# The latent's statistics and norm read its matmul bank directly

## The chip, the core and the metric

The kernel runs as one program on one core of a Trainium2 chip. The core has a matmul engine (TensorE, written PE in the profile, its weight loads PEld), VectorE (DVE), ScalarE (ACT), GpSimd (POOL) and SyncE (SP, which here issues DMAs). Each engine has its own queue of instructions and runs them in order; the queues meet only through semaphores. TensorE writes its results into eight banks of PSUM, here called bank 0 to bank 7; DVE and ACT read them there; POOL works on SBUF only in this kernel. The metric is the time of the whole program on the device in microseconds (us), the median of three runs. Lower is better.

## The reference

The input is 16 sequences of 256 tokens with 128 features. Three layers follow one another: a feed-forward block (half added to the residual), multi-query attention, and the same feed-forward block again. A feed-forward block is a small causal attention over a latent (MLA), then a mixture of four experts of which each token takes one (MoE):

```python
def mla_attention(x, ...):
    q = (x @ Wq.T) ...                        # 16 heads of 8
    latent = layernorm(x @ Wdkv.T, ln_g, ln_b)  # 64 wide
    k = (latent @ Wuk.T) ...
    v = (latent @ Wuv.T) ...
    q, k = apply_rope(q), apply_rope(k)
    scores = q @ k.T / sqrt(8); causal mask; softmax
    return (attn @ v) @ Wo.T
def layernorm(x, g, b, eps=1e-05):
    mu = mean(x); var = mean((x - mu) ** 2)
    return (x - mu) * rsqrt(var + eps) * g + b
x = x + mla_attention(rmsnorm(x, norm1_w), ...)
x = x + moe(rmsnorm(x, norm2_w), ...)
```

The change concerns only `latent`: the mean and the variance of its 64 values for each token, and the normed latent.

## The kernel before

The program has five stages in a row: MLA of the first block (about the first 325 us), MoE, multi-query attention (MQA), MLA of the second block (to about 1037 us, its first steps run ahead inside the end of MQA), MoE. `mla_phase` builds both MLA stages; `base` is 0 in the first and 16 in the second, and shifts all semaphore counts.

An MLA stage is a software pipeline over the 16 sequences. `Program.run` goes through steps `i`, and each step has six slots `s`; every engine has a function `slot(i, s)` (L378, L472, L559, L739, L921) that says in what order it does which piece of work of which sequence: the scores of sequence `i + 1`, the shifted scores and exponentials of `i`, the latent of `i + 3`, the output and the routing of `i - 2` and `i - 3`. A sequence is 256 tokens, handled as `KT` = 2 tiles of 128 tokens on the partitions.

Three of the eight banks (0 to 2) are shared by 13 small products in a fixed order (`TURNS`, `BANK`, L169 to L175). Before a product writes its bank, `turn` (L768) waits for `S.taken` of the product that had the bank before it, which `before` (L202) finds. Bank 2 goes round as `wo`, `latent`, `latent_t`, `head_t`. Banks 3 and 4 hold plain scores, from which DVE takes row maxima (`maxima`, L674); TensorE writes the next slot's causal bounds into them (`causal_bounds`, L869) once the maxima are taken. Banks 5 and 6 hold shifted scores, of which ACT takes exponentials (L509); POOL masks them (`causal`, L433), and TensorE then multiplies them with the values (`value_products`, L903).

The way of one latent, in step `i` for sequence `i + 3`, by line:

- slot 2, PE: `latent` (L781), four matmuls into bank 2, 128 columns in all (2 tiles of 64); then `q` (L785) into bank 0.
- slot 2, DVE, `latent_stats` (L636): after the two maxima of slot 1 it copies the 128 columns from bank 2 to the tile `lat` (L639), waits for its own copy, takes `bn_stats` of each tile (L644) and `bn_aggr` (L648). Behind it stand `rotary_products` of q (L654, L655), from step 3 on `choose` (six small operations, L697 to L710), and the maxima of slot 2 (L674); then `row_stats` (L620) in slot 3.
- slot 2, POOL, `latent_factors` (L406): four operations (L409 to L414) that make the scale `lrs` and the shift `lshift`.
- slot 3, ACT, `norm_latents` (L524): two activations that read `lat` and write `latn` (L528), which counts `S.latn`.
- slot 4, PE: `latent_t` (L790) transposes `latn` into bank 2. It waits for `S.latn` of the same sequence (L788), besides the `S.taken["latent"]` that `turn` waits for.

Where the pipeline fills and empties, TensorE also runs products whose results nobody reads (`keep_busy`, L912).

Of the kernel before, what the change touches and what calls it, by code (L numbers as in the profile page):

```python
# [12 lines left out]
ACT = mybir.ActivationFunctionType  # L13
# [3 lines left out]
P = 128  # L17
NB, SEQ, D = 16, 256, 128
NT = NB * SEQ // P
KT = SEQ // P  # L20
MH, MD = 16, 8
HH = MH // 2
LAT = 64
# [178 lines left out]
def before(kind, b):  # L202

    bank = BANK[kind]
    line = [(k, i + off) for i in range(FIRST_STEP, LAST_STEP) for k, off in TURN_ORDER
            if BANK[k] == bank and 0 <= i + off < NB]
    at = line.index((kind, b))
    return line[at - 1] if at else None
# [63 lines left out]
def mla_phase(nc, T, S, base, moved=None, L=None, A=None):  # L272
# [3 lines left out]
    with tiles:  # L276
        def sb(name, shape, dt=F32):
            return tiles.enter_context(nc.sbuf_tensor(f"mla{base}_{name}", shape, dt))
# [5 lines left out]
        ratio = sb("ratio", [P, UN_RING, KT])  # L284
        un = sb("un", [P, UN_RING, KT, D])
        unT = sb("unT", [D, SEQ])
        lat = sb("lat", [P, KT, LAT])
        lst6 = sb("lst6", [P, KT, 6])
        lmv = sb("lmv", [P, KT, 2])
        lveps = sb("lveps", [P, KT])  # L290
        lrs = sb("lrs", [P, KT])
        latn = sb("latn", [P, KT, LAT])
# [10 lines left out]
        misc = {kind: banks[BANK[kind]] for kind, _ in TURN_ORDER}  # L303
# [21 lines left out]
        def n(b):  # L325

            return max(b + base + 1, 0)
# [172 lines left out]
        def scalar_program(act):  # L500
# [23 lines left out]
            def norm_latents(b):  # L524
                act.wait_ge(S.lat_rnorm, n(b))
                act.wait_ge(S.turn["latent_t"], n(b - 1))
                for k in range(KT):
                    ins = act.activation(latn[:, k, :], lat[:, k, :], ACT.Identity, scale=lrs[:, k:k + 1],  # L528
                                         bias=lshift[:, k:k + 1])
                ins.then_inc(S.latn, 1)  # L530

# [27 lines left out]
            def slot(i, s):  # L559
# [5 lines left out]
                if s == 3 and ok(i + 3):  # L565
                    norm_latents(i + 3)
# [44 lines left out]
        def vector_program(dve):  # L611
# [23 lines left out]

            def latent_stats(b):  # L636
                dve.wait_ge(S.turn["latent"], n(b))
                dve.wait_ge(S.latn, n(b - 1))
                dve.tensor_copy(lat[:, :, :], misc["latent"][:, 0:KT * LAT].rearrange("p (k c) -> p k c", k=KT))\  # L639
                    .then_inc(S.taken["latent"], 1)  # L640
                dve.wait_ge(S.taken["latent"], n(b))
                dve.wait_ge(S.lat_rnorm, n(b - 1))
                for k in range(KT):
                    ins = dve.bn_stats(lst6[:, k, :], lat[:, k, :])  # L644
                ins.then_inc(S.lat_bn, 1)
                dve.wait_ge(S.lat_bn, n(b))
                for k in range(KT):
                    ins = dve.bn_aggr(lmv[:, k, :], lst6[:, k, :])  # L648
                ins.then_inc(S.lat_stats, 1)
# [117 lines left out]
        def tensor_program(pe):  # L767
            def turn(kind, b):  # L768

                prev = before(kind, b)  # L770
                if prev:
                    pe.wait_ge(S.taken[prev[0]], n(prev[1]))
                bank = misc[kind]
                if kind == "un_t":
                    pe.wait_ge(S.un, n(b))
                    for k in range(KT):
                        ins = pe.transpose(bank[:, k * P:(k + 1) * P], un[:, b % UN_RING, k, :], T.ident[:, :])
                elif kind == "latent":
                    pe.wait_ge(S.taken["un_t"], n(b))
                    for k in range(KT):  # L780
                        ins = pe.matmul(bank[:, k * LAT:(k + 1) * LAT], unT[:, k * P:(k + 1) * P], T.wdkv[:, :],  # L781
                                        start=True, stop=True)
                elif kind == "q":
                    for half, w in enumerate((T.wq, T.wq_swap)):
                        ins = pe.matmul(bank[:, half * SEQ:(half + 1) * SEQ], w[:, :], unT[:, :],  # L785
                                        start=True, stop=True)
                elif kind == "latent_t":
                    pe.wait_ge(S.latn, n(b))  # L788
                    for k in range(KT):
                        ins = pe.transpose(bank[0:LAT, k * P:(k + 1) * P], latn[:, k, :], T.ident[:, :])  # L790
                elif kind == "k":
                    pe.wait_ge(S.taken["latent_t"], n(b))
                    for half, w in enumerate((T.wuk, T.wuk_swap)):
                        ins = pe.matmul(bank[:, half * SEQ:(half + 1) * SEQ], w[:, :], latT[:, b % 2, :],  # L794
                                        start=True, stop=True)
                elif kind == "v":
                    for k in range(KT):
                        ins = pe.matmul(bank[:, k * D:(k + 1) * D], latT[:, b % 2, k * P:(k + 1) * P], T.wuv[:, :],
                                        start=True, stop=True)
                elif kind == "gate_t":  # L800
                    pe.wait_ge(S.xn, n(b))
                    for k in range(KT):
                        ins = pe.transpose(bank[:, k * P:(k + 1) * P], rows[b % PLACED][:, k, ROW_XN:ROW_XN + D], T.ident[:, :])
                elif kind == "gate":
# [3 lines left out]
                    for k in range(KT):  # L808
                        ins = pe.matmul(bank[:, k * NE:(k + 1) * NE], xgT[:, k * P:(k + 1) * P], T.gate[:, :],
                                        start=True, stop=True)  # L810
                elif kind == "rank":
# [6 lines left out]
                    for k in range(KT):  # L818
                        ins = pe.matmul(total, T.ones_bf[:, :], onehot[:, k, :], start=False, stop=(k == KT - 1),
                                        skip_group_check=True)  # L820
                elif kind == "head_t":
                    for g in range(2):
                        pe.wait_ge(S.ov_taken[g], n(b))
                    for k in range(KT):
                        for g in range(2):
                            at = (k * 2 + g) * P
                            ins = pe.transpose(bank[:, at:at + P], ot[:, g, k * P:(k + 1) * P], T.ident[:, :])
                elif kind == "out_t":
                    pe.wait_ge(S.taken["head_t"], n(b))
                    for k in range(KT):  # L830
                        ins = pe.transpose(bank[:, k * P:(k + 1) * P],
                                           on[:, k * MH:(k + 1) * MH, :].rearrange("p h d -> p (h d)"), T.ident[:, :])
                elif kind == "wo":
                    pe.wait_ge(S.taken["out_t"], n(b))
                    for k in range(KT):
                        ins = pe.matmul(bank[:, k * D:(k + 1) * D], onT[:, k * P:(k + 1) * P], T.wo[:, :],
                                        start=True, stop=True)
                else:
                    for half in range(2):
                        pe.wait_ge(S.mx_done[half], nu(b, SLOTS - 1))  # L840
                    for k in range(KT):
                        ins = pe.transpose(bank[0:MH, k * P:(k + 1) * P], mx[b % 2][:, k, :], T.ident[:, :])
# [1009 lines left out]
def build(nc, A, out):  # L1852
    ctx = ExitStack()
    with ctx:
# [50 lines left out]
        with nc.Block("layers") as block:  # L1905
            phase = mla_phase(nc, T, mla, 0, L=L, A=A)
            for programs in phase:
                pass
            run_phase(block, programs, range(FIRST_STEP, LAST_STEP))
            moe_phase(nc, block, T, moe, 0, T.middle, mla.sorted)  # L1910
            phase = mla_phase(nc, T, mla, NB, moved=mqa.x)
            mqa_phase(nc, block, T, mqa, moe.stored, next(phase))
            for programs in phase:
                pass
            run_phase(block, programs, range(REST, LAST_STEP))
            moe_phase(nc, block, T, moe, 1, out.rearrange("b s d -> (b s) d"), mla.sorted)
# [16 lines left out]
```

## Time and profile before

| what | us |
|---|---|
| median of three runs | 1140.59 |
| the three runs | 1140.59, 1136.96, 1140.59 |
| the profiled execution | 1139.48 |
| its span from first to last instruction | 1137.8 |
| PE busy | 1078.6 (95%) |
| DVE busy | 795.4 (70%) |
| ACT busy | 681.2 (60%) |
| POOL busy | 634.6 (56%) |

The profile is of one execution; the span is from the start of its first instruction to the end of its last, and its device time is 1.68 us more. Busy shares are averages over all five stages. The granted clock of TensorE over the whole span was 0.981 of full speed. In the rows below a line number such as L674 is that of the kernel printed above, and `bank` stands for any of the PSUM banks.

### The profile page before, as it was taken

What the parts mean: (1) busy time and instruction counts of PE and PEld (TensorE: products, weight loads), DVE (VectorE), ACT (ScalarE), POOL (GpSimd) and SP (SyncE); (2) the same over time, 40 slices, a digit from 0 to 9 for tenths busy, and PEclk for the clock granted to TensorE, in tenths of its full rate; (3) what the DMA queues carried; (4) which work ended last, traced back from release to release, by engine and by line L of the source; (5) the groups of instructions that cost most, each with busy time, mean ns of one, the idle gap of its engine ahead of it and who ended that gap; (6) DMA issues with size and microseconds to landing.
All of it is one profiled execution on the core that took longest, in us unless ns stands there. A gap on an engine that the chain in (4) does not pass through costs nothing.

```text
span 1137.8 us, 28542 instructions
## 1 busy us (share of the span) xinstructions
PE 1078.6 (95%) x9513; PEld 740.0 (65%) x9513; DVE 795.4 (70%) x2362; ACT 681.2 (60%) x1893; POOL 634.6 (56%) x1206
## 2 busy tenths in 40 slices
PE   8999999999999998999999999789999999999995
PEld 4567677666557765777777776446666767655774
DVE  3778888886434436888888888377888888743443
ACT  4367776775612216888888888326777777661221
POOL 6578888885624551122222222647898888662554
PEclk9999999998999999999999999689999999999998
DMA  5443453342064622000000000132344234206461
GB/s 158 105 131 106 129 163 82 85 100 69 31 213 152 225 77 68 1 2 1 0 0 0 0 1 1 38 75 59 66 99 107 70 90 107 69 31 219 151 226 63
DMA packets 54155, 95.89 MB, mean 84 GB/s; under 512 B 5966, under 2 KB 38170, under 8 KB 54032
## 3 DMA queue, kind: packets, MB, share of 16 engines
q1 hardware_dynamic: 47120, 77.27, 25.0%
q0 software_dynamic: 6912, 17.06, 4.0%
q8 instruction: 68, 1.11, 0.4%
q14 instruction: 55, 0.45, 0.1%
HBM read 36.23 MB, written 25.03 MB: 54 GB/s over the span
## 4 chain that ended last, share of the span: by engine, by line
PE 69%; DVE 13%; issue 7%; ACT 4%; POOL 4%; DMA 2%; SPq 1%; ACTq 0%; DVEq 0%; POOLq 0%
PE bank L881 6%; PE bank L1294 6%; PE bank L1285 6%; PE bank L903 6%; PE bank L1713 5%; DVE mla_mx L674 5%; PE bank L869 5%; PE bank L1728 4%; PE bank L857 4%; PE bank L912 4%; PE bank L1697 3%; PE bank L794 3%; PE bank L1753 3%; ACT mqa_pr L1522 2%; PE bank L1719 2%
## 5 line engine op out<-in xcount | busy, mean ns | idle before, releaser
L509 ACT ACTIVATE mla_pr<-bank 128x512 f32<-128x512 f32 x384 | 208.3, 594 | 122.1 <-PE bank L857 121.7
L674 DVE TENSOR_REDUCE mla_mx<-bank 128x2 f32<-128x512 f32 (+1 forms) x384 | 246.6, 683 | 46.9 <-PE bank L881 43.0
L433 POOL TENSOR_SCALAR_AFFINE_SELECT mla_pr<-mla_pr 128x256 f32<-128x256 f32 (+1 forms) x384 | 179.0, 484 | 60.5 <-ACT mla_pr L509 54.5
L1522 ACT ACTIVATE mqa_pr<-bank,mqa_nmax 128x256 f32<-128x256 f32 x256 | 117.9, 482 | 0.6
L869 PE MATMUL bank<-neg,ident_bf 128*128 128x256 bf16 (+1 forms) x384 | 100.8, 314 | 15.3 <-DVE mla_mx L674 14.3
L881 PE MATMUL bank<-stack 60*128 60x256 f32 (+1 forms) x1024 | 108.2, 311 | 0.0
L1221 DVE TENSOR_SCALAR moe_h<-bank,moe_w 128x512 f32<-128x512 f32 x44 | 32.9, 748 | 99.6 <-PE bank L1285 99.6
L881 PEld LDWEIGHTS bank<-stack 60*128 60x128 f32 x1024 | 72.4, 188 | 45.0 <-issue 34.8
L1529 ACT ACTIVATE mqa_pt<-bank 128x512 f32<-128x512 f32 x128 | 78.0, 609 | 37.2 <-PE bank L1713 36.0
L903 PE MATMUL bank<-mla_pr,va 128*32 128x256 f32 (+1 forms) x2048 | 97.8, 332 | 2.6 <-POOL mla_pr L433 2.4
L857 PE MATMUL bank<-stack 62*128 62x256 f32 (+1 forms) x1024 | 92.3, 279 | 1.5 <-ACT mla_pr L509 1.5
L1294 PEld LDWEIGHTS bank<-moe_w,moe_h 128*128 128x128 f32 x640 | 79.3, 192 | 19.1 <-issue 19.1
L1154 ACT ACTIVATE moe_h<-bank,moe_w 128x512 f32<-128x512 f32 x44 | 30.2, 687 | 101.1 <-PE bank L1285 101.1
L1713 PE MATMUL bank<-ident,mqa_pr 128*128 128x128 f32 x512 | 83.5, 286 | 7.4 <-ACT mqa_pt L1529 6.3
L912 PE MATMUL bank<-neg,ident_bf 128*128 128x512 bf16 x336 | 86.3, 392 | 4.3 <-POOL neg L136 4.3
L462 POOL DMA_INDIRECT sorted_rows<-mla_rows,mla_pos x64 | 65.3, 1020 | 33.1 <-issue 33.1
L1285 PE MATMUL bank<-moe_xT,moe_w 128*128 128x512 f32 x176 | 82.6, 594 | 0.0
L1630 DVE TENSOR_SCALAR mqa_pr<-mqa_pr,mqa_recs 128x256 f32<-128x256 f32 x256 | 79.2, 352 | 4.5
L1617 DVE TENSOR_REDUCE mqa_nmax<-bank 128x2 f32<-128x512 f32 x128 | 81.5, 679 | 0.9 <-PE bank L1697 0.7
L903 PEld LDWEIGHTS bank<-mla_pr,va 128*32 128x32 f32 x2048 | 58.9, 110 | 34.9 <-issue 10.4
L1294 PE MATMUL bank<-moe_w,moe_h 128*128 128x128 f32 x640 | 81.2, 275 | 0.0
L1713 PEld LDWEIGHTS bank<-ident,mqa_pr 128*128 128x128 f32 x512 | 53.7, 141 | 41.5 <-issue 30.9
(201 smaller groups left out, 2321.3 us busy)
## 6 DMA issues: line engine op xcount, KB each, us to landing
stack<-mla_parts SPq DMA_DIRECT2D x128, 256.0 KB, 4.5
moe_rows<-sorted_rows SPq DMA_DIRECT2D x20, 784.0 KB, 4.8
moe_w<-in_experts SPq DMA_DIRECT2D x22, 578.0 KB, 5.8
sorted_rows<-spare SPq DMA_DIRECT2D x8, 784.0 KB, 3.9
X<-middle SPq DMA_DIRECT2D x3, 512.0 KB, 6.2
moe_rows<-sorted_rows SPq DMA_DIRECT2D x2, 528.0 KB, 5.1
sorted_rows<-mla_rows,mla_pos POOLq DMA_INDIRECT x64, 2.7
middle<-moe_o,moe_ids POOLq DMA_INDIRECT x44, 3.7
```

What stands on the lines that cost most here:

```text
L433: ins = pool.affine_select(out=view, in_=view, compare_op=ALU.is_ge, fill=0.0, base=0, pattern=[[0, heads], [1, P]], channel_multiplier=-1)
L509: act.activation(pr[:, 2 * v + half, :], st[half][:, :], ACT.Exp, scale=MSCALE)\
L674: dve.tensor_reduce(mx[b % 2][:, t, half * HH + h:half * HH + h + heads], heads_of(mxp[half], v), AX.X, ALU.max, negate=True).then_inc(S.m ...
L857: ins = pe.matmul(st[half][:, m * size:(m + 1) * size], keys(buf, half, SHIFTED_ROWS, h + m, t0, P), queries(buf, half, SHIFTED_ROWS, h + ...
L869: pe.matmul(heads_of(mxp[half], v)[:, :, t * P:(t + 1) * P], T.ident_bf[:, :], T.neg[:, 0:heads, :], start=True, stop=False, skip_group_ch ...
L881: ins = pe.matmul(mxp[half][:, m * size:(m + 1) * size], queries(buf, half, PLAIN_ROWS, h + m, t * P, P), keys(buf, half, PLAIN_ROWS, h + ...
L903: ins = pe.matmul(ov[2 * VW * m:2 * VW * (m + 1), kt * P:SEQ], va[b % VA_BUFS][:, block_at:block_at + 2 * VW], pr[:, 2 * v + half, at:at + ...
L912: pe.matmul(bank[:, :], T.ident_bf[:, :], T.neg[:, :, :], start=True, stop=True)
L1285: pe.matmul(hp[q][:, :], w[c % W_BUFS][:, W_IN + q * P:W_IN + (q + 1) * P], xT[buf][:, :], start=True, stop=True)\
L1294: ins = pe.matmul(yp[buf][:, k * D:(k + 1) * D], h[q][:, k * P:(k + 1) * P], w[c % W_BUFS][:, W_OUT + q * D:W_OUT + (q + 1) * D], start=(q ...
L1522: ins = act.activation(pr[:, h % PR4, t, :], sp_[p % 2][m][:, t * SEQ:(t + 1) * SEQ], ACT.Exp, bias=nmax[:, h, t:t + 1], accum_out=sums[:, ...
L1713: ins = pe.transpose(ptp[:, at:at + P], pr[:, h % PR4, t, kt * P:(kt + 1) * P], T.ident[:, :])
```

## The change

The tile `lat` goes. `bn_stats` on DVE and the norming activations on ACT read bank 2 themselves. DVE no longer copies, no longer waits for its copy, and no longer waits for the previous sequence's `latn`; its wait for the previous `lat_rnorm` stands ahead of `bn_aggr` and not ahead of `bn_stats`. `S.taken["latent"]` is no longer counted: `turn` waits for `S.latn` where the bank was the latent's before.

```diff
-        lat = sb("lat", [P, KT, LAT])
...
-                    ins = act.activation(latn[:, k, :], lat[:, k, :], ACT.Identity, scale=lrs[:, k:k + 1],
+                    ins = act.activation(latn[:, k, :], misc["latent"][:, k * LAT:(k + 1) * LAT], ACT.Identity, scale=lrs[:, k:k + 1],
                                          bias=lshift[:, k:k + 1])
...
             def latent_stats(b):
                 dve.wait_ge(S.turn["latent"], n(b))
-                dve.wait_ge(S.latn, n(b - 1))
-                dve.tensor_copy(lat[:, :, :], misc["latent"][:, 0:KT * LAT].rearrange("p (k c) -> p k c", k=KT))\
-                    .then_inc(S.taken["latent"], 1)
-                dve.wait_ge(S.taken["latent"], n(b))
-                dve.wait_ge(S.lat_rnorm, n(b - 1))
                 for k in range(KT):
-                    ins = dve.bn_stats(lst6[:, k, :], lat[:, k, :])
+                    ins = dve.bn_stats(lst6[:, k, :], misc["latent"][:, k * LAT:(k + 1) * LAT])
                 ins.then_inc(S.lat_bn, 1)
                 dve.wait_ge(S.lat_bn, n(b))
+                dve.wait_ge(S.lat_rnorm, n(b - 1))
...
                 prev = before(kind, b)
-                if prev:
+                if prev and prev[0] == "latent":
+                    pe.wait_ge(S.latn, n(prev[1]))
+                elif prev:
                     pe.wait_ge(S.taken[prev[0]], n(prev[1]))
```

## Rows read from the trace of the kernel before

**Rows 1.** The page, part 4: shares of the chain that ended last, by engine.
```profile
PE 69%; DVE 13%; issue 7%; ACT 4%; POOL 4%; DMA 2%; SPq 1%; ACTq 0%; DVEq 0%; POOLq 0%
```

**Rows 2.** PE's waits, 97 to 253 us: who for whom, us, times, longest.
```profile
PE bank L869 <- DVE mla_mx L674: 2.2, 10, 0.3
```

**Rows 3.** The same view, 811 to 966 us.
```profile
PE bank L869 <- DVE mla_mx L674: 2.1, 10, 0.2
```

**Rows 4.** Timeline of DVE in one step: start, us, engine, line, operation.
```profile
195.87 0.68 DVE L674 TENSOR_REDUCE mla_mx<-bank 128x2 f32<-128x512 f32 x1
196.47 0.28 DVE L639 COPY mla_lat<-bank 128x128 f32<-128x128 f32 x1
196.78 0.35 DVE L644 BATCH_NORM_STATS2 mla_lst<-mla_lat 128x6 f32<-128x64 f32 x2
...
199.08 1.28 DVE L674 TENSOR_REDUCE mla_mx<-bank 128x4 f32<-128x512 f32 x2
```

**Rows 5.** Timeline of PE in the same step; idle time and its releaser in brackets.
```profile
194.35 0.44 PE L869 MATMUL bank<-neg,ident_bf 128*128 128x256 bf16 x2
194.72 0.51 PE L881 MATMUL bank<-stack 60*128 60x256 f32 x4
...
199.93 0.27 PE L869 MATMUL bank<-neg,ident_bf 128*128 128x256 bf16 x1
200.41 0.28 PE L869 MATMUL bank<-neg,ident_bf 128*128 128x256 bf16 x1 [0.21 <-DVE mla_mx L674]
200.63 0.39 PE L881 MATMUL bank<-stack 60*128 60x256 f32 x2
...
207.16 0.42 PE L903 MATMUL bank<-mla_pr,va 128*32 128x256 f32 x4
```

**Rows 6.** Timeline of POOL in the same step.
```profile
205.50 1.23 POOL L433 TENSOR_SCALAR_AFFINE_SELECT mla_pr<-mla_pr 128x512 f32<-128x512 f32 x2
```

**Rows 7.** Timeline of ACT in the same step.
```profile
200.11 0.41 ACT L543 ACTIVATE mla_rows<-X 128x256 f32<-128x256 f32 x1
200.42 0.38 ACT L522 ACTIVATE mla_ot<-bank 128x256 f32<-128x256 f32 x1
...
201.40 1.09 ACT L509 ACTIVATE mla_pr<-bank 128x512 f32<-128x512 f32 x2 [0.30 <-PE bank L857]
```

**Rows 8.** The chain that ended last, 0 to 60 us: start, us, what.
```profile
49.93 0.21 DVE mla_lat L639
...
57.69 1.19 POOL mla_pr L433 x2
...
59.02 1.02 PE bank L903 x13
```

**Rows 9.** The same chain, 729 to 743 us.
```profile
729.74 0.30 DVE mla_lat L639
```

**Rows 10.** Timeline of DVE in step 1, where it has no routing work yet.
```profile
66.08 0.41 DVE L655 TENSOR_TENSOR mla_t_sin<-bank,latent_weights 128x256 f32<-128x256 f32 x1
66.62 0.69 DVE L674 TENSOR_REDUCE mla_mx<-bank 128x4 f32<-128x512 f32 x1
```

**Rows 11.** DVE by line, whole span: busy us, mean ns | idle before.
```profile
L674 DVE TENSOR_REDUCE mla_mx<-bank 128x2 f32<-128x512 f32 (+1 forms) x384 | 246.6, 683 | 46.9 <-PE bank L881 43.0
...
L1627 DVE RECIPROCAL mqa_recs<-mqa_sums 128x2 f32<-128x2 f32 x128 | 21.1, 165 | 24.5 <-ACT mqa_pr L1522 18.7
...
L687 DVE SCALAR_TENSOR_TENSOR mla_rows<-mla_un,mla_ratio,bank 128x128 f32<-128x128 f32 x64 | 18.8, 330 | 12.7 <-PE bank L836 12.7
L620 DVE BATCH_NORM_STATS2 mla_st<-X 128x6 f32<-128x128 f32 x64 | 15.2, 278 | 1.8 <-DMA latent_rows<-in_latent_rows 1.2 <-DMA X<-in_x 0.5
...
L644 DVE BATCH_NORM_STATS2 mla_lst<-mla_lat 128x6 f32<-128x64 f32 x64 | 11.3, 219 | 1.1
L661 DVE RECIPROCAL mla_rec<-bank 128x32 f32<-128x32 f32 x32 | 11.2, 349 | 5.2 <-PE bank L827 4.9
...
L639 DVE COPY mla_lat<-bank 128x128 f32<-128x128 f32 x32 | 9.0, 282 | 8.3 <-PE bank L781 8.3
```

## The prediction

> **What bounds the kernel now.** I began with the chain that ended last. TensorE holds 69% of it, DVE 13%, ACT and POOL 4% each [rows 1]. So a saving on DVE is worth something only where PE stands waiting for DVE, and the next view is the list of PE's waits, taken over the middle of each MLA stage, where the pipeline is full. In 97 to 253 us it has a single row: the causal bounds (L869) wait for the maxima (L674), ten times, 2.2 us in all [rows 2]. In 811 to 966 us it is the same row again, ten times, 2.1 us [rows 3]. That is one wait in each of steps 3 to 12 of each stage, 20 in the program. The reader should see how regular this is: one place in the code, not scatter.
>
> Then the timelines of one such step. DVE ends the maxima of slot 1, copies the latent at 196.47, starts `bn_stats` at 196.78, and works on without a pause (rotation, the routing choice) until the maxima of slot 2, 199.08 to 200.36 [rows 4]. PE issues the first causal bound of slot 3 at 199.93; the second can only start at 200.41, 0.05 after the second maximum ends [rows 4, 5]. The copy is therefore on the path that sets the length of the step: DVE runs it between two PE releases and is the last to be ready.
>
> **What the change does, and what each part costs.** There are 32 latents, 16 for each stage.
>
> *The copy.* From the start of the copy to the start of `bn_stats` is 196.78 − 196.47 = 0.31 us: the copy's 0.28, and the wait for its own completion [rows 4]. Without it `bn_stats` can start where the copy did, since it then waits for the same semaphore of PE. DVE gains 0.31 for each latent, before the price of the new source.
>
> *`bn_stats` out of a bank.* The trace has none. The nearest rows: the copy reads 128 columns of a bank in 282 ns; `bn_stats` on 128 columns of SBUF takes 278, on 64 columns 219 [rows 11]. Same size, other source, other operation: 4 ns apart. A second line: the maxima read 512 columns of a bank in 683 ns; between 128 columns (282, the copy) and 512 that is 1.04 ns a column, so 64 columns would take 282 − 64 × 1.04 = 215. I take 219, so no change. The low bound is 215. A dearer row is L687, which reads 128 columns of a bank in 330, 52 more than `bn_stats` at that size, though it has two more operands [rows 11]. The farthest row is the reciprocal of 32 scattered bank columns, 349 ns against 165 for 2 columns of SBUF: 184 / 30 = 6.1 ns a column [rows 11]. At that rate 64 columns would take 165 + 62 × 6.1 = 543 ns. Between these I take the value of the copy, because it reads this very bank in this very order.
>
> The Trainium skill speaks against the change here: Perfetto Trace Analysis, section Optimizing Scalar/DVE Operations, puts the overhead of a DVE operation at about 60 ns on SBUF and about 125 on PSUM. By the Trainium skill's figures, as an estimate, two `bn_stats` would give back 0.13 of the 0.31. The copy's row, which is no dearer than `bn_stats` of SBUF at the same size, does not show this difference.
>
> *The norm on ACT out of the bank.* ACT reads 256 columns of SBUF in 0.41 and of a bank in 0.38 [rows 7]. So the two activations should gain 0.03 each at best; the low bound of the gain is nothing, and a loss would have to come from a source that is faster in every row I can compare. I count zero, for ACT is not what PE waits for here.
>
> *Waits.* The wait for `latn` of the previous sequence and the moved wait for `lat_rnorm` are for work of a step ago. On PE the wait for `taken["latent"]` becomes one for `latn`; the only product that follows `latent` in bank 2 is `latent_t`, which already waited for the same `latn` at L788. The bank is held no longer than before and nothing is queued behind a new wait. All of this costs nothing, and its cover is not other work but the order of the bank.
>
> *What PE can take of the 0.31.* Where nothing holds it up, PE goes from its first causal bound to the next scores in 194.72 − 194.35 = 0.37; in the place that waits it takes 200.63 − 199.93 = 0.70 [rows 5]. So PE could be 0.33 earlier, more than the 0.21 that the row shows as idle, because the shown idle time begins only at the modelled end of the first matmul. Next I looked at who is late then. ACT has 0.30 of idle time ahead of the next exponentials, all of it waiting for PE [rows 7]. POOL ends the masks of this step at 205.50 + 1.23 = 206.73, and PE takes the masked tile at 207.16 [rows 5, 6]. In a place where PE does wait for that mask, it starts 59.02 − (57.69 + 1.19) = 0.14 after the mask's end [rows 8]. So POOL leaves 207.16 − 206.73 − 0.14 = 0.29. POOL's masks follow its other work and don't come earlier. The smallest of 0.31, 0.33, 0.30 and 0.29 is 0.29: the step gets shorter by that, and POOL's mask is what is late next, by a hair.
>
> *The other twelve latents.* In steps −1, 1 and 2 of each stage DVE has no routing work and waits for PE anyway: it is done with the rotation at 66.49 and starts the maxima at 66.62 [rows 10]. The copy's time only makes that pause longer: six latents, nothing gained. In step 0 the chain goes through the copy and on through POOL to the masks for which PE waits at 59.02 [rows 8]. There the gain is between 0 and 0.31; I take 0.2, since ACT's exponentials, which POOL also needs, move only as far as PE does: twice 0.2. The second latent of the second stage, run while MQA empties, has its copy in the chain too, and no cover behind it [rows 9]: 0.3. The remaining three stand behind fillers, POOL's set-up or MQA's work on ACT: nothing.
>
> **The sum.** 20 × 0.29 = 5.8, plus 0.4, plus 0.3: 6.5 us. From the profiled execution's 1139.48 that gives 1133.0. The median shown is 1.1 above that execution and the fastest run 2.5 below; with the same shift the runs after would lie between 1130.5 and 1134.1. I take 1133.0. It is 0.57% off the profiled time; 0.5%, about what a measurement of this kernel can tell from no change, is 5.7 us, so the forecast lies only just on the side of faster.
>
> **The rivals.**
>
> *The read is dearer out of a bank.* At 52 ns more for each `bn_stats` (L687's excess) the step gains 0.31 − 0.10 = 0.21, so 20 × 0.21 + 0.3 + 0.2 = 4.7: 1134.8. Against it: the copy's row. For it: L687's row. The Trainium skill's Perfetto Trace Analysis, in the section named above, is on this side too; by its figures, as an estimate, the gain would be 0.18 a step, some 4.0 us, and about 1135.5.
>
> *Another engine takes the gain.* POOL's mask has only 0.29 to give, and ACT 0.30. If POOL's chain slips by 0.14, as it would if it waits once more for an exponential behind the shortened part, the step gains 0.15: 20 × 0.15 + 0.7 = 3.7, 1135.8. For it: ACT, POOL and PE have 0.30, 0.29 and 0.33 to give, all within 0.04 of one another. Against it: POOL still pauses for ACT once in each step and catches up there.
>
> *The change does nothing for the time.* DVE is freed, but PE is held at the same place by something that the wait's row hides behind DVE. Then it stays at 1139.5, give or take a run's spread. Against it: the second bound starts 0.05 after the maximum, so DVE is what it waits for [rows 4, 5].
>
> *Slower.* `bn_stats` reads the bank at the reciprocal's rate: 543 in place of 219, two of them 0.65 more, less 0.31: DVE ends 0.34 later in each step. 20 × 0.34 = 6.8; the six steps with a pause of 0.13 lose 0.21 each, 1.3; the other three 0.34 each, 1.0: 9.1 us, 1148.6. It turns from gain to loss at 219 + 155 = 374 ns for one `bn_stats`. Against it: the reciprocal's columns lie 16 apart and its own arithmetic may be what is slow, while the latent's columns lie side by side and the copy reads them at full rate.
>
> **How the numbers follow.** Forecast 0.54, dearer read 0.17, another engine 0.13, nothing 0.09, slower 0.07. The low end, 1130, is the forecast counted from the fastest run shown, with half a microsecond for PE's full 0.33 a step. The high end, 1138, takes in the dearer read and the engine that takes over, with a run's spread above them; what is left out is most of "nothing" and all of "slower". Faster by over 0.5%: three quarters of the forecast and a little of the next two, where a spread between runs of 3.6 us helps, 0.46. Slower by over 0.5%: 0.07. Within 0.5%: the rest, 0.47.
>
> **What would show it.** Right: no copy row; `bn_stats` from `bank` at 210 to 230 ns; the rows of PE's waits for L674 in both windows gone or under 0.5 us; in their place small waits of L903 for POOL, under 0.1 each; ACT's pause ahead of L509 down from 0.30 to almost nothing. Wrong: `bn_stats` at 270 or more (dearer read); L903 waiting 0.1 or more in each step (POOL); or the wait at L869 still ten times 0.2 with a maximum that ends earlier (nothing).

## The result, and the profile after

The changed kernel takes 1134.72 us (median of 22 runs, 1132.59 to 1139.54); the kernel before, run beside it, 1140.95 (22 runs, 1135.84 to 1148.43). The ratio is 0.995, 95% interval 0.9939 to 0.9962. In a second set it was 1134.6 against 1140.28 (6 and 23 runs), 0.9943 (0.9922 to 0.9965). So it is faster by 5.7 to 6.2 us. The forecast was 1133.0, in 1130 to 1138, with a gain of 6.5. The total came out right. The largest term of the sum did not, and something that the prediction never named made up for it.

The profiled execution took 1133.58 us, its span is 1131.9. First the page's part 4, the chain by engine, to set beside [rows 1]:

```profile
PE 74%; DVE 10%; issue 5%; ACT 4%; POOL 4%; DMA 2%; SPq 1%; ACTq 0%; POOLq 0%; DVEq 0%
```

DVE's share fell from 13 to 10%, and PE took it up. Next the groups of DVE by line (busy us, mean ns | idle before, releasers), against [rows 11]:

```profile
L669 DVE TENSOR_REDUCE mla_mx<-bank 128x2 f32<-128x512 f32 (+1 forms) x384 | 246.4, 682 | 45.3 <-PE bank L878 41.7
...
L649 DVE TENSOR_TENSOR mla_t_cos<-bank,latent_weights 128x256 f32<-128x256 f32 x64 | 27.0, 423 | 26.3 <-PE bank L791 20.0 <-PE bank L782 4.3 <-issue 0.3
...
L638 DVE BATCH_NORM_STATS2 mla_lst<-bank 128x6 f32<-128x64 f32 x64 | 11.3, 217 | 9.4 <-PE bank L778 9.4
```

`bn_stats` out of the bank takes 217 ns, where it took 219 out of SBUF: the new source costs nothing. The new thing is in the row of L649, the first product of the rotation: 4.3 us of its idle time end with PE's L782, the products of q (2.2 in the trace of before).

PE's waits in steps 3 to 12, first stage (97 to 253 us) and second (805 to 961), against [rows 2, 3]:

```profile
PE bank L866 <- DVE mla_mx L669: 0.4, 2, 0.2
PE bank L866 <- DVE mla_mx L669: 0.4, 2, 0.3
```

In the first window ten pauses, 2.2 us together, have become two, 0.4 us together; the second is the same (2.1 before). ACT's norm, out of the bank:

```profile
L527 ACT ACTIVATE mla_latn<-bank,mla_lshift,mla_lrs 128x64 f32<-128x64 f32 x64 | 22.5, 409 | 20.0 <-POOL mla_lshift L413 20.0
```

It was 436 ns out of the tile: 27 ns less for each.

**How long a step is.** I measure a step from PE's first latent product of one sequence to that of the next, and take the mean over the nine distances between latents 6 and 15, which run in steps 3 to 12. Before, these products start at 95.93 and 245.28 us in stage one, 809.29 and 958.53 in stage two: 16.59 and 16.58 us a step. After: 94.62 and 242.69, 804.62 and 952.64: 16.45 and 16.45. A steady step is shorter by 0.14 us, not by the predicted 0.29. Three of these eighteen distances are longer than the others in the changed kernel (16.54 to 16.63; the rest lie near 16.42); I don't know why.

**Why 0.14.** The timeline of DVE in such a step, after (start, us), against [rows 4]:

```profile
193.02 1.29 DVE L669 TENSOR_REDUCE mla_mx<-bank 128x2 f32<-128x512 f32 x2 [0.29 <-PE bank L878]
194.23 0.35 DVE L638 BATCH_NORM_STATS2 mla_lst<-bank 128x6 f32<-128x64 f32 x2
194.61 0.25 DVE L643 BATCH_NORM_AGGREGATE mla_lmv<-mla_lst 128x2 f32<-128x6 f32 x2
194.93 0.42 DVE L649 TENSOR_TENSOR mla_t_cos<-bank,latent_weights 128x256 f32<-128x256 f32 x1
```

and of PE:

```profile
193.31 0.66 PE L778 MATMUL bank<-latent_weights,mla_unT 128*128 128x64 f32 x4
193.81 1.08 PE L782 MATMUL bank<-mla_unT,latent_weights 128*128 128x256 f32 x4
```

q's products end at 193.81 + 1.08 = 194.89; the rotation starts 0.04 later. `bn_aggr` had ended at 194.86, so DVE now stands for q. The same place in the kernel before, PE first, then DVE (rows not among those ahead of the prediction):

```profile
196.05 1.08 PE L785 MATMUL bank<-mla_unT,latent_weights 128*128 128x256 f32 x4
```

```profile
197.17 0.25 DVE L648 BATCH_NORM_AGGREGATE mla_lmv<-mla_lst 128x2 f32<-128x6 f32 x2
197.34 0.39 DVE L654 TENSOR_TENSOR mla_t_cos<-bank,latent_weights 128x256 f32<-128x256 f32 x1
```

There q's products ended at 197.13 and could release the rotation at 197.17; it began at 197.34. So q had 0.17 to spare, and this was the shortest of all the slacks on the path. It could be read before the change, from two timelines that I had open. I read DVE's as "works on without a pause" and didn't ask what each of its instructions was released by.

That DVE is still late shows a little further on in the same step, on PE, though the view of the waits has no row for it:

```profile
197.69 0.60 PE L866 MATMUL bank<-neg,ident_bf 128*128 128x256 bf16 x2
198.22 0.51 PE L878 MATMUL bank<-stack 60*128 60x256 f32 x4
```

From the first causal bound to the next scores PE takes 198.22 − 197.69 = 0.53. It was 0.70 before, and is 0.37 where nothing holds PE up [rows 5]. So 0.17 of the 0.33 is gone and 0.16 is left; it lies ahead of the modelled end of the first matmul, where no idle time is shown.

**Where the 5.9 us between the two traces lie.** I compared the start of each PE instruction in the two traces. After is ahead by 1.05 us at the transposes of the first latent (15.91 against 16.97; in the other traces they start between 16.05 and 16.79, in no clear order of the kernels, so this is mostly the start-up of the one execution), by 0.26 more through step 0, by 1.45 through the steady steps of stage one, by 2.7 between 277 and 285, by 1.3 at the first expert's rows. It loses 2.3 by the hand-over from MQA to stage two and gains 1.45 in stage two. The terms that belong to the changed steps are 0.26 + 1.45 + 1.45 = 3.2. The stretch at 277 to 285 us, before and then after (the columns are busy us and instructions of PE, PEld, DVE, ACT, POOL; then the granted clock, DMA's share, GB/s):

```profile
277.00:285.00 8.00, 7.33 (x61) 4.20 (x61) 4.16 (x12) 3.75 (x12) 2.94 (x6) 0.57 0.01 5
```

```profile
277.00:285.00 8.00, 7.04 (x103) 4.59 (x95) 5.69 (x14) 5.35 (x13) 4.45 (x11) 1.00 0.01 2
```

In before's profiled execution TensorE was granted its lower level, 1.2 GHz, for most of this stretch, and got through 61 matmuls where the other got through 103. That is no work of the change's: the changed kernel's second trace, after_again, has such a stretch at the same place:

```profile
277.00:291.00 14.00, 13.14 (x128) 8.42 (x120) 7.35 (x20) 7.51 (x18) 7.51 (x15) 0.76 0.09 31
```

It explains this pair of traces. It doesn't explain two medians. So two questions went to the chip: is q's product really what took half of the step's gain, and where do the other 3 us of the median come from?

### The profile page after: what moved, and what is told of

The parts are those of the page before. It is cut to its first block, busy times and chain, and to the rows that moved or that the text cites. A ratio compares the mean times of both kernels' runs of the same rounds, so it can differ in the third digit from the quotient of the medians.

```text
span 1131.9 us, 28478 instructions
## 1 busy us (share of the span) xinstructions
PE 1074.0 (95%) x9513; PEld 738.1 (65%) x9513; DVE 789.2 (70%) x2330; ACT 679.3 (60%) x1893; POOL 634.5 (56%) x1206
## 4 chain that ended last, share of the span: by engine, by line
PE 74%; DVE 10%; issue 5%; ACT 4%; POOL 4%; DMA 2%; SPq 1%; ACTq 0%; POOLq 0%; DVEq 0%
PE bank L878 7%; PE bank L1291 6%; PE bank L1282 6%; PE bank L900 6%; PE bank L1710 5%; PE bank L866 5%; PE bank L854 4%; DVE mla_mx L669 4%; PE bank L1725 4%; PE bank L909 4%; PE bank L1694 3%; PE bank L791 3%; PE bank L782 3%; PE bank L1750 3%; ACT mqa_pr L1519 2%
```

## The experiments

The table has all kernels but the changed one. "Steady step" is the mean distance just defined, in stage one and two (in three_copies's second stage it holds a stretch at the lower clock). The last column counts runs above 1139.55 us, the slowest run of fill_step0; I chose that level after I had seen the times. Of the 120 runs of the kernel before that stand beside other kernels, 80 are above it; of the changed kernel's 28, none. The kernel before, run beside these kernels, had a median of 1141.42 (29 runs, beside before_again, choose_first, copy_later and three_copies), 1140.28 (23, beside act_only and before_filled), 1140.26 (33, beside choose_again, late_only, early_only and fill_step0) and 1140.67 (13, beside late_filled). The ratio is that of the record; it isn't the quotient of the medians, and where the times are spread unevenly the two differ (late_only: 0.9992 and 0.9972).

| kernel | median, us (runs) | ratio to before, 95% | steady step | above 1139.55 |
|---|---|---|---|---|
| before_again | 1140.9 (12) | 0.9995 (0.9977 to 1.0014) | 16.59, 16.57 | 8 |
| act_only | 1140.66 (12) | 0.9988 (0.9971 to 1.0005) | 16.60, 16.58 | 7 |
| choose_first | 1133.94 (12) | 0.995 (0.9928 to 0.9972) | 16.30, 16.30 | 2 |
| choose_again | 1133.28 (10) | 0.9952 (0.9935 to 0.997) | 16.32, 16.32 | 0 |
| copy_later | 1137.21 (12) | 0.998 (0.9957 to 1.0003) | 16.48, 16.43 | 4 |
| three_copies | 1158.36 (6) | 1.0154 (1.0131 to 1.0177) | 16.97, 17.30 | 6 |
| before_filled | 1141.7 (12) | 1.0011 (0.9996 to 1.0026) | 16.59, 16.58 | 10 |
| late_only | 1137.04 (12) | 0.9992 (0.9969 to 1.0014) | 16.42, 16.42 | 1 |
| early_only | 1137.45 (12) | 0.9988 (0.997 to 1.0006) | 16.58, 16.58 | 4 |
| fill_step0 | 1138.13 (12) | 0.9983 (0.9967 to 1.0) | 16.60, 16.58 | 0 |
| late_filled | 1135.23 (8) | 0.9957 (0.9939 to 0.9974) | 16.42, 16.42 | 0 |

### DVE's order behind the statistics: choose_first, choose_again

```
 if s == 2 and ok(i + 3):
     latent_stats(i + 3)
-    rotary_products("q", 0, i + 3)
 if s == 2 and ok(i - 3):
...
     choose(i - 3)
+if s == 2 and ok(i + 3):
+    rotary_products("q", 0, i + 3)
```

> The changed kernel, with DVE's routing choice put ahead of the rotation of q. Theory: in the changed kernel DVE gains only 0.16 of the copy's 0.31 us a step, since its rotation then waits for TensorE's product q (t_cos starts 0.04 after the last q matmul). With the choice between them that wait is covered: the steps 3 to 12 of both stages get 0.10 to 0.15 shorter, until POOL's mask or TensorE itself is late; 2 to 3 us below the changed kernel, ratio to the kernel before 0.992 to 0.994. Rival 1 (POOL's mask already limits the changed kernel's steps): no step gets shorter, TensorE's waits for POOL's masks at the value products grow to about 0.1 in each step, ratio 0.995. Rival 2 (q's rotated sum on POOL comes late because the rotation now starts 0.7 later): POOL's chain is pushed and the step grows, ratio 0.996 to 1.000.

> The changed kernel with DVE's choice of the expert ahead of the rotation of q instead of behind it, so that DVE doesn't stand before q's products. Theory: steady steps at 16.30 us, 0.15 below the changed kernel's 16.45 and 0.29 below the kernel before's 16.59; 20 such steps make 3 us less than the changed kernel, a ratio of 0.992 to the kernel before if both spend as long at the lower clock. Rival, that the steady steps' gain is eaten by more time at the lower clock: the changed kernel's 0.9945.

The same step on DVE in choose_first:

```profile
194.20 0.35 DVE L638 BATCH_NORM_STATS2 mla_lst<-bank 128x6 f32<-128x64 f32 x2
194.59 0.25 DVE L643 BATCH_NORM_AGGREGATE mla_lmv<-mla_lst 128x2 f32<-128x6 f32 x2
194.75 0.13 DVE L692 TENSOR_TENSOR mla_lg<-bank,spread 128x8 f32<-128x8 f32 x1
...
195.82 0.42 DVE L649 TENSOR_TENSOR mla_t_cos<-bank,latent_weights 128x256 f32<-128x256 f32 x1
```

The choice starts 0.16 after `bn_aggr`'s start, where the rotation needed 0.32 in the changed kernel, and the rotation finds q long done. The steady step is 16.30 and 16.30: 0.29 below the kernel before, the very figure of the prediction, and 0.15 below the changed kernel. PE has no wait left in either window that the view lists, and here it isn't a hidden one either:

```profile
197.66 0.44 PE L867 MATMUL bank<-neg,ident_bf 128*128 128x256 bf16 x2
198.03 0.50 PE L879 MATMUL bank<-stack 60*128 60x256 f32 x4
```

From the first bound to the scores it is 198.03 − 197.66 = 0.37, the unhindered figure. So q's product was what held back the other half, and with that gone POOL's mask, ACT and PE do leave the 0.29 that was read from their rows.

On the median this is less clear: 1133.94 and 1133.28, against 1134.72 and 1134.6 of the changed kernel. The 22 runs of this version have a median of 1133.79, the 28 of the changed kernel 1134.72: 0.9 us apart where 20 steps should make 3, and the intervals of the ratios lie over one another. Its spans are the shortest traced, 1129.5 and 1128.8. The expected ratio of 0.992 to 0.994 wasn't reached. The table of runs at a like clock, at the end of the experiments, has this version 2.3 us below the changed kernel, by 6 of its runs. A gain over the changed kernel is likely, and not shown by the medians.

### ACT's part alone: act_only

```
-    ins = act.activation(latn[:, k, :], lat[:, k, :], ACT.Identity, scale=lrs[:, k:k + 1],
+    ins = act.activation(latn[:, k, :], misc["latent"][:, k * LAT:(k + 1) * LAT], ACT.Identity, scale=lrs[:, k:k + 1],
...
+if prev and prev[0] == "latent":
+    pe.wait_ge(S.latn, n(prev[1]))
```

> The kernel before, with ACT alone reading the latent out of its bank; DVE still copies and takes its statistics from the copy. Theory (ACT is not what TensorE waits for; the two activations get 0.03 shorter each): ratio 0.999 to 1.000, TensorE waits ten times 0.2 for the maxima in each stage as before. Rival (part of the gain is ACT's): ratio below 0.998.

The norm takes 409 ns here too, the steps are 16.60 and 16.58, PE still waits ten times for 2.2 us, and the ratio's interval takes in 1. Neither ACT's cheaper read nor the bank that is held until the norm is done moves anything.

### The copy kept, but behind the statistics: copy_later

```
+for k in range(KT):
+    ins = dve.bn_stats(lst6[:, k, :], misc["latent"][:, k * LAT:(k + 1) * LAT])
...
     ins = dve.bn_aggr(lmv[:, k, :], lst6[:, k, :])
 ins.then_inc(S.lat_stats, 1)
+dve.wait_ge(S.latn, n(b - 1))
+dve.tensor_copy(lat[:, :, :], misc["latent"][:, 0:KT * LAT].rearrange("p (k c) -> p k c", k=KT))\
+    .then_inc(S.taken["latent"], 1)
```

> The kernel before, with the statistics taken from the bank and the copy made behind them, for ACT alone. Theory (what counts is DVE's time between two releases of TensorE, not how early the statistics are ready): DVE does the same work as before less one wait of 0.035 us, the causal bounds still wait ten times 0.2 in each stage, 0.5 to 1 us below the kernel before, ratio 0.999 to 1.000. Rival (the latent's own way to its transposes is what counts): the statistics are ready 0.31 earlier, and the time is that of the changed kernel, ratio 0.995.

I expected almost nothing and was wrong. The step is 16.48 and 16.43, about all that the change itself gains. DVE's timeline:

```profile
195.05 0.25 DVE L645 BATCH_NORM_AGGREGATE mla_lmv<-mla_lst 128x2 f32<-128x6 f32 x2
195.22 0.26 DVE L648 COPY mla_lat<-bank 128x128 f32<-128x128 f32 x1
195.39 0.41 DVE L654 TENSOR_TENSOR mla_t_cos<-bank,latent_weights 128x256 f32<-128x256 f32 x1
```

From the copy's start to the next instruction's start it is 195.39 − 195.22 = 0.17 here, and was 0.31 ahead of `bn_stats`, which had to wait until the copy was complete [rows 4]. And 0.17 is about the time that DVE would stand for q anyway. A second sign of the q wait: the copy can be put back into it at next to no cost. The rival of the expectation, that the latent's own way to its transposes counts, is not told apart by this run alone, for the statistics are earlier here too. choose_first speaks against it: there they are no earlier than in the changed kernel, and the step is 0.15 shorter.

### Two copies more: three_copies

```
+for extra in range(2):
+    dve.tensor_copy(lat_more[:, extra, :, :],
+                    misc["latent"][:, 0:KT * LAT].rearrange("p (k c) -> p k c", k=KT))
 dve.tensor_copy(lat[:, :, :], misc["latent"][:, 0:KT * LAT].rearrange("p (k c) -> p k c", k=KT))\
     .then_inc(S.taken["latent"], 1)
```

The two tiles are read by nobody.

> The kernel before, with the latent copied twice more, into tiles that nobody reads. Two more copies take about 0.40 us of DVE in each of 32 latents. Theory (DVE's time is on the path in steps 3 to 12 of both stages, and time added there counts in full while time removed counts only until q is waited for): 20 times 0.40, plus 6 times 0.27 in the steps where DVE paused 0.13, plus three times 0.4: 10.8 us above the kernel before, ratio 1.009. Rival (the gain of the change lies elsewhere, in the clock or in the transfers, and the steps are not set by DVE): ratio 1.000 to 1.003.

DVE's timeline in such a step:

```profile
199.45 0.48 DVE L641 COPY mla_lat_more<-bank 128x128 f32<-128x128 f32 x2
199.85 0.28 DVE L643 COPY mla_lat<-bank 128x128 f32<-128x128 f32 x1
```

Each of the extra copies takes 281 ns, but nothing waits for its completion, and the next one starts 0.20 after it: the two put 199.85 − 199.45 = 0.40 us ahead of the old one, as expected. The steady step of stage one grows by 0.37, to 16.97, so nearly all of it counts. PE's waits in 97 to 253 us:

```profile
PE bank L873 <- DVE mla_mx L678: 2.8, 9, 0.3
```

So DVE's work at this place sets the step, as the prediction said. Twenty steps at 0.37 are 7.5 us, and the distances ahead of them add some 2.5; the median rose by 17, where 10.8 was expected. The trace has three stretches at a granted clock of 0.5 in the middle of the MLA stages (from 257, 291 and 875 us), where before's profiled execution had one, and the granted clock of its six runs is 0.974 on average, where it is 0.981 in the 29 of the kernel before beside it. That pointed to the clock as the second part of the effect.

### Pauses of the steady steps filled: before_filled, and the kernel before again

```
 pe.wait_ge(S.mx_done[half], nu(b, v) - 1)
+if half == 0 and v == 3 and 4 <= b <= 13:
+    keep_busy(mxp[0], 1)
```

The kernel before was also run as a kernel of its own, and the changed one too (its times stand with the result).

> The kernel before, unchanged, against itself. Between the two traces at hand TensorE is 1.05 us ahead by the latent transposes of the first sequence (which the input's landing sets), 2.7 us more between 277 and 284 us, where the kernel before had a granted clock of 0.55 and the changed one 1.00, 1.3 us more at the first expert rows, and it gives 1.6 us back where MQA empties. If these four are chance, this run's trace shows them otherwise than the first trace of the same kernel did: ratio 1.000 (0.997 to 1.003), and the dip at 277 us absent in some traces. If the dip belongs to the kernel before, it is here again, with some 2.7 us.

> The changed kernel, unchanged. Ratio 0.995 as at first; theory (fewer dips of the clock with the pauses gone): most times lie near 1134 and at most a fifth above 1138, and its trace has a granted clock of 1.00 all through the steps 3 to 12. Rival (chance): a dip inside an MLA stage in this trace and in as many of its times as for the kernel before, where some two thirds lie above 1139.

> The kernel before, with one more matmul of 512 columns that nobody reads ahead of the causal bounds of slot 3 in the steps 3 to 12 of both stages: there TensorE waits for DVE's maxima 0.3 us anyway, and the matmul takes 0.21, so no work comes later. Theory (TensorE's pauses of 0.2 in each step make the granted clock fall in the middle of a stage more often, some 3 us each time, and the change gains a part of its time by taking these pauses away): the steps keep their length, but the dips become rarer, the median falls by 2 to 4 us, ratio 0.9965 to 0.998. Rival (the dips come by chance, whatever the pauses are): ratio 1.000 to 1.001.

With an unread product in the place of each of the 20 pauses the view of PE's waits lists nothing in 97 to 253 us, the steps stay at 16.59, and the time stays too, against the theory of the expectation. The profiled executions of before_again and before_filled both have a stretch at the lower clock near 54 us; before's first one had it near 278, and that of after_again near 281. So the steady steps' pauses are not what brings it, and its place isn't the kernel's own. The stretch in before_again:

```profile
52.00:66.00 14.00, 13.43 (x95) 8.20 (x94) 7.79 (x18) 7.16 (x17) 8.05 (x18) 0.63 0.20 38
```

The step that holds it takes 19.16 us, 15.45 where the clock stays up: 3.7 us for one such stretch. Just ahead of it PE stood twice, in step 0:

```profile
51.82 0.28 PE L869 MATMUL bank<-neg,ident_bf 128*128 128x256 bf16 x1 [0.66 <-DVE mla_mx L674]
52.42 0.28 PE L869 MATMUL bank<-neg,ident_bf 128*128 128x256 bf16 x1 [0.32 <-DVE mla_mx L674]
```

The traces of before, act_only and late_only have these two pauses too (in three_copies the first is 1.05), and no such stretch near 54 us. In the changed kernel the first pause is 0.49, since the copy of step 0 is gone. That gave a theory: the shorter pause makes the lower clock rarer there, which would be worth up to 3.7 us in the runs it spares.

### The change in halves: late_only, early_only

`copied(b)` is `b <= 5` in late_only and `b >= 6` in early_only; latents 6 to 15 are those of the steady steps.

```
+def latent(b, k):
+    return lat[:, k, :] if copied(b) else misc["latent"][:, k * LAT:(k + 1) * LAT]
...
+if copied(b):
+    dve.wait_ge(S.latn, n(b - 1))
+    dve.tensor_copy(lat[:, :, :], misc["latent"][:, 0:KT * LAT].rearrange("p (k c) -> p k c", k=KT))\
+        .then_inc(S.taken["latent"], 1)
+    dve.wait_ge(S.taken["latent"], copies(b))
 for k in range(KT):
+    ins = dve.bn_stats(lst6[:, k, :], latent(b, k))
```

> The changed kernel in the steps from 3 on of either MLA stage (latents 6 to 15), the kernel before (copy into the tile, statistics and norm from the tile) in the steps ahead of them. Theory, that the steady steps give 0.14 us each and that the rest of the measured 6.2 us is TensorE at its lower clock less often, set off by the longer pauses of step 0: the steady steps stand at 16.45 us as in the changed kernel, step 0 shows PE's pauses of 0.66 us as before, and the time falls by 2.8 us only, a ratio of 0.9975 to the kernel before. Rival, that step 0 has no part in it and the steady steps alone make the gain, clock included: a ratio of 0.995, as the changed kernel's. By the prediction's terms it would be 5.8 us, 0.995.

> The other half: bank read by the latents 0 to 5 of either stage, copy kept for 6 to 15. Theory: the steady steps stand at 16.59 us as before; PE's pauses in step 0 are 0.49 and 0.32 us instead of 0.66 and 0.31, 0.2 us of gain, and if these pauses set off the lower clock, the median falls by about 3 us, a ratio of 0.997. Rival, that step 0 has nothing to do with the clock: 0.2 to 0.5 us, a ratio of 0.9997. The two halves together should come to the changed kernel's 0.9945 if they add.

The traces divide as they should. In late_only the steps are 16.42 (without the three longer ones of the changed kernel) and PE has its pause of 0.66 in step 0; in early_only they are 16.58 and the longest pause is 0.50. PE's waits from 36 to 66 us, in late_only and in early_only:

```profile
PE bank L885 <- DVE mla_mx L686: 2.4, 7, 0.7
```

```profile
PE bank L885 <- DVE mla_mx L686: 2.2, 7, 0.5
```

The medians fell by 3.2 and 2.8 us, which add to 6.0, near the changed kernel's 5.7 to 6.2. But the ratios' intervals take in 1 and 0.9975 both. The medians of the halves alone decide nothing.

### Step 0's pauses filled: fill_step0, late_filled

```
 if ok(i + 1):
+    if L and i == 0 and s == 3:
+        keep_busy(ov, 3)
...
+if L and i == 1 and s == 0:
+    keep_busy(ov, 3)
 value_products(i + VALUE_SLOTS[s][0], VALUE_SLOTS[s][1])
```

fill_step0 is the kernel before with these lines, late_filled is late_only with them.

> The kernel before, copy and all, with three unread 512-column products put into each of the two longest pauses of PE in the first MLA stage's step 0 (0.66 us ahead of the causal bounds of the fourth slot, 0.78 us ahead of the first value products of the next step). They leave no work undone and end about when the wait ends. Theory (pauses of step 0 set off the lower clock): no stretch at a granted clock of 0.5 near 54 us and a median some 2 to 3 us lower, a ratio of 0.998. Rival: the low clock comes as before, ratio 1.000 to 1.001.

> The kernel with the change in the steps from 3 on alone, and in the first MLA stage's step 0 three unread 512-column products in each of PE's two longest pauses, as in the run that had only these. If the steady steps give 2.8 us (16.45 us a step) and shorter pauses in step 0 make the stretches at a granted clock of 0.5 near 54 us rarer, as the two halves apart suggest (3.2 us and 2.1 us of their medians), the two add to about 5.3 us, a ratio of 0.995, as the changed kernel's, though step 0 still copies. Rival, that the fillers did nothing for the clock: 0.9975, as the steady steps' 2.8 us alone give.

PE's waits from 36 to 66 us in fill_step0, where the kernel before has 2.4 us, seven times, longest 0.7, and 0.8 for POOL's mask:

```profile
PE bank L869 <- DVE mla_mx L674: 1.8, 6, 0.3
```

and its stretch from 52 to 66 us, beside that of before_again above:

```profile
52.00:66.00 14.00, 13.38 (x133) 8.97 (x132) 10.35 (x26) 8.24 (x19) 10.62 (x24) 1.00 0.40 115
```

PE is busy as long (13.38 against 13.43) and does 133 matmuls instead of 95. With not one step shorter the median fell by 2.1 us, ratio 0.9983, and none of the 12 runs is above 1139.55 us, where 22 of the 33 of the kernel before beside it are. Its lowest time is no lower than before's (1135.87 against 1134.99). So the fillers take away the upper part of the spread and don't shift the rest, as fewer stretches at the lower clock would. The granted clock of the runs agrees: 0.984 on average in these 12, 0.981 in the 33 beside them. Its own trace still has two short stretches, from 278 us on. late_filled comes to 0.9957 (0.9939 to 0.9974): the changed kernel's figure, though its step 0 copies, and its interval leaves out the rival's 0.9975, by a hair. But the granted clock of its runs is 0.981 on average, and 0.982 in the 13 beside them; so its time doesn't show that the fillers raised the clock.

**Runs at a like clock.** The record has the granted clock of these runs, averaged over the span of each (for the kernel before, of 110 of its 132). The table takes only runs at 0.984 or above, a level that I chose after I had seen the times. "By the steps" is ten times the shortening of a steady step in each stage, plus that of step 0.

| kernel | runs at 0.984 or above | their median, us | below the kernel before | by the steps |
|---|---|---|---|---|
| before | 25 of 110 | 1137.56 | | |
| changed | 19 of 28 | 1134.28 | 3.3 | 3.2 |
| choose_first, choose_again | 6 of 22 | 1131.97 | 5.6 | 6.0 |
| late_only | 5 of 12 | 1134.86 | 2.7 | 3.3 |
| early_only | 7 of 12 | 1137.12 | 0.4 | 0.6 |
| copy_later | 3 of 12 | 1134.98 | 2.6 | 2.9 |
| late_filled | 3 of 8 | 1135.22 | 2.3 | 3.3 |
| act_only | 3 of 12 | 1137.2 | 0.4 | 0 |
| fill_step0 | 9 of 12 | 1138.11 | −0.5 | 0 |

before_filled and three_copies have no run there. Most rows rest on few runs, and an average over the span doesn't tell where the lower clock lay. Within about 1 us the steps account for what is left of each difference. What the changed kernel gains beyond them goes with the first column of numbers: more of its runs have a high average clock.

## Why the prediction came out as it did

- **DVE's copy was on the path of the steady steps, 20 of them:** right. Eight of the ten pauses of each stage are gone from the view, and adding copies lengthens the step by nearly all the time that they take.
- **0.31 us of DVE time a latent, `bn_stats` at 219:** right, 217 measured. The Trainium skill (Perfetto Trace Analysis, section Optimizing Scalar/DVE Operations) puts DVE's overhead at about 60 ns on SBUF and about 125 on PSUM. For the source of `bn_stats` no such difference shows here (219 and 217). The copy's row, which was chosen over L687's, was the right neighbour. Both "dearer read" and "slower" fall by this.
- **"The smallest of 0.31, 0.33, 0.30 and 0.29": the step that failed.** A fifth slack was missing from the list, that of q's products ahead of the rotation: 0.17. The term of 20 × 0.29 = 5.8 measured 20 × 0.14 = 2.8. That DVE "works on without a pause" was true of the kernel before and stopped being true with the change. What would have shown POOL as late next didn't show: PE's waits for the mask come to 2.3 us in 4 times in the whole span, and ACT's pause ahead of the exponentials is 0.20, not almost nothing. This case is nearest the rival "another engine takes the gain", which gave 0.15 a step and 1135.8. Its number for the step was right, but it named POOL, and it was PE by way of q. choose_first shows that the 0.29 was there to be had.
- **Step 0, 0.2 in either stage:** right. The distance between latents 3 and 4 went from 15.45 to 15.23 in stage one and from 15.45 to 15.22 in stage two.
- **Nothing from the other latents of steps −1, 1 and 2:** right in stage one, where the distances around them are unchanged to 0.01 (14.95 ahead of step 0, 15.66 behind it), and behind step 0 of stage two. The one ahead of it, in the hand-over, varies from 16.46 to 17.08 in before, before_again, act_only, before_filled and fill_step0, which all copy in every step, so nothing can be read from its 16.94 and 16.51 in the two traces of the changed kernel.
- **0.3 at the hand-over to stage two:** can't be told. The chain there goes through the rotation and POOL now, and TensorE's clock, granted at 0.70 on average from 705 to 750 us before and from 700 to 745 after, moves this stretch by more than 0.3 from one execution to the next: from the first latent product of stage two to the seventh it is 92.05 us in before's trace and 93.95 in before_again's (93.96 after).
- **ACT's norm and the waits at nothing:** right, shown apart by act_only.
- **What the sum never had:** the terms that are right come to 2.8 + 0.4 = 3.2 us, and the median moved by 5.7 to 6.2. Among runs at a like clock it is 3.3. The other 2.5 to 3 us are runs that no longer fall into the upper part of before's spread, and they go with the granted clock: 19 of the changed kernel's 28 runs are at 0.984 or above, 25 of the 110 of the kernel before. That the kernel before has stretches at the lower clock inside its MLA stages, and that one near 54 us costs 3.7 us, is shown. Why the changed kernel has fewer is not. That PE's longer pause in step 0 has a part in it is supported by fill_step0 (9 of 12 runs there) and early_only (7 of 12). Against it stand choose_first and choose_again, whose longest pause for the maxima in step 0 is 0.5 as the changed kernel's (6 of 22), copy_later with the same (3 of 12, and 4 of 12 above 1139.55) and late_filled, where it is filled (3 of 8). Open, then: what raises the clock of the changed kernel, and how the 2.5 to 3 us divide between step 0 and elsewhere.

The steps' 3.2 us alone would have meant 1136.3 from the profiled 1139.48. The forecast of 1133.0 was near the measured 1134.7 by two errors of about the same size and opposite sign: that the total came out was luck.

## What to carry to other kernels

List the slack of every instruction between the one that gets earlier and the one that must profit, its own operands from other engines too: an instruction that shows no pause may have a tenth of a microsecond to spare and no more. A copy whose completion the next instruction waits for costs its own time and that wait on the path; behind the work that needs its data it can cost half, or hide. Where a median moves by more than the steps do, compare the granted clock stretch by stretch and the spread of the runs before crediting the change's mechanism with the whole.

## What was not expected of the hardware

- TensorE's granted clock drops to its lower level of 1.2 GHz in stretches inside MLA stages in which PE is busy 13.43 of 14 us, after pauses of 0.66 and 0.32 us (before_again, near 54 us); in other executions with the same pauses it doesn't drop there, or drops elsewhere. One such stretch cost 3.7 us.
- Six unread 512-column products in two of PE's waits left the kernel no slower (0.9983, interval to 1.0).
- Of two DVE copies of 128 columns in a row the second starts 0.20 us after the first, though each takes 281 ns (three_copies); an instruction that waits for the copy's completion starts 0.31 after it.
- ACT reads a 64-column operand out of a bank in 409 ns, out of SBUF in 436; DVE's `bn_stats` takes 217 and 219.
